# Attention: a new order of the parts of a step on three engines, and a TensorE loop of 16 units per turn in place of 4

### What does this kernel compute?

```python
h = h + _L0_attn_ref(_layernorm(h), Wq, Wk, Wv, Wo, bo)
# _L0_attn_ref:
q = (x @ Wq).reshape(B, T, H, D).transpose(0, 2, 1, 3)      # k and v likewise
wei = jnp.einsum('bhtd,bhsd->bhts', q, k) * scale
wei = wei + ALIBI_SLOPES[:, None, None] * rel[None, :, :]
wei = jnp.where(causal[None, None], wei, -jnp.inf)
wei = jax.nn.softmax(wei, axis=-1)
out = jnp.einsum('bhts,bhsd->bhtd', wei, v)
return out.transpose(0, 2, 1, 3).reshape(B, T, H * D) @ Wo + bo
```

### What does the change do?

Four edits, all in `attention`. TensorE does `project` first in a slot, and `query_rows` last. `weigh`, which took half of a unit's 16 blocks of probabilities at a time, takes a quarter (one PSUM bank of `pv_ps`), at slot 7 of the step before and at slots 0, 3 and 4. ScalarE and VectorE take their parts of a slot in another order: ScalarE evicts the projection ahead of the exponentials, and VectorE reduces the maxima of the head before (`maxima(a, p - 1)`) ahead of the projection's low half. TensorE's program has 16 steps written out, a loop of 16 units per turn (48 units), and four steps behind it; its tiles with four buffers are then indexed by `way % 4`. The other engines keep loops of four units.

```diff
                 # ScalarE
                     def values(k):
                         act.wait_ge(v_full, 2 * a.n + k + 1)
                         if later(2, 2):
-                            act.wait_ge(pv_full, 2 * a.n - 3 + k)
+                            act.wait_ge(pv_full, 4 * a.n - 6 + 2 * k)
...
-                    def invert(q):
-
-                        act.wait_ge(pv_full, 2 * c.n + q + 1)
+                    def log_sums(q):
+                        act.wait_ge(pv_full, 4 * c.n + 2 * q + 2)
                         if q or later(4, 1):
                             act.wait_ge(inv_done, 2 * c.n + q)
                         act.activation(log_sum[:], pv_ps[:, :, S:2 * S], ACT.Ln).then_inc(log_done, 1)
+
+                    def invert(q):
+
                         act.wait_ge(log_done, 2 * c.n + q + 1)
...
-                        if p == 2 and has(1, units):
-                            act.wait_ge(turned, n + 1)
-                            if later(1, 4):
-                                act.wait_ge(score_full, 8 * (n - 3))
-                            act.activation(x1[:, n.way], misc[:, 0:PT], ACT.Copy).then_inc(x1_done, 1)
+                        if p in (1, 5) and has(4, units):
+                            invert(p // 4)
+                        if projection(p, has):
+                            stage, h = projection(p, has)
+                            u = unit(stage)
+                            act.wait_ge(g_full, 8 * u.n + h + 1)
+                            if later(stage, 2):
+                                act.wait_ge(score_full, 8 * u.n - 11 + h // 2)
+                            act.activation(gs[:, u.parity, h], g_ps[:, 0:PT], ACT.Copy, scale=1.0 / WS).then_inc(g_high, 1)
                         if key_pair(p, has):
...
                             if later(stage, 1):
-                                act.wait_ge(pv_full, 2 * u.n - 1 + j // 4)
+                                act.wait_ge(pv_full, 4 * u.n - 3 + j // 2)
...
-                        if p == 1 and has(4, units):
-                            invert(0)
-                        if p == 3 and has(2, units):
+                        if p == 1 and has(1, units):
+                            act.wait_ge(turned, n + 1)
+                            if later(1, 4):
+                                act.wait_ge(score_full, 8 * (n - 3))
+                            act.activation(x1[:, n.way], misc[:, 0:PT], ACT.Copy).then_inc(x1_done, 1)
+                        if p == 2 and has(2, units):
                             values(0)
...
-                        if p == 5 and has(4, units):
-                            invert(1)
-                        if p == 6 and has(2, units):
+                        if p in (0, 4) and has(4, units):
+                            log_sums(p // 4)
+                        if p == 5 and has(2, units):
                             values(1)
...
                 # VectorE
+                    def maxima(u, h):
+                        dve.wait_ge(max_full, 8 * u.n + h + 1)
+                        dve.tensor_reduce(block_max[:, :, h, :], max_ps[:, :, 0:3 * T].rearrange("p b (k t) -> p b k t", k=3),
+                                          AX.X, ALU.max).then_inc(max_done, 1)
+
                     for p in range(slots):
+                        if p == 2 and has(1, units):
+                            dve.wait_ge(x1_done, n + 1)
+                            dve.tensor_tensor(x2[:, n.way], misc[:, 0:PT], x1[:, n.way], ALU.subtract).then_inc(x2_done, 1)
                         if p == 0 and has(3, units):
+                            maxima(b, NH - 1)
...
+                        if p == 1 and has(2, units) and later(2, 1):
+                            dve.wait_ge(row_max_done, 2 * a.n)
+                        if p and has(2, units):
+                            maxima(a, p - 1)
+                        if projection(p, has):
+                            stage, h = projection(p, has)
+                            u = unit(stage)
+                            dve.wait_ge(g_high, 8 * u.n + h + 1)
+                            low = gs[C:2 * C, u.parity, h]
+                            dve.scalar_tensor_tensor(out=low, in0=g_ps[C:2 * C, 0:PT], scalar=1.0 / WS, in1=low,
+                                                     op0=ALU.mult, op1=ALU.subtract).then_inc(g_low, 1)
...
+                        if p in (1, 5) and has(4, units):
+                            divide(p // 4)
...
-                        if has(2, units):
-                            dve.wait_ge(max_full, 8 * a.n + p + 1)
-                            if p == 0 and later(2, 1):
-                                dve.wait_ge(row_max_done, 2 * a.n)
-                            dve.tensor_reduce(block_max[:, :, p, :],
-                                              max_ps[:, :, 0:3 * T].rearrange("p b (k t) -> p b k t", k=3),
-                                              AX.X, ALU.max).then_inc(max_done, 1)
...
                 # TensorE
-                    def weigh(q):
-
-                        if q or later(4, 1):
-                            pe.wait_ge(heads_done, 2 * c.n + q)
-                        pe.wait_ge(v_done, 2 * c.n + q + 1)
-                        pe.wait_ge(blocks_added, 8 * c.n + 4 * q + 4)
+                    def weigh(stage, group):
+
+                        u, q = unit(stage), group // 2
+                        if q or later(stage, 1):
+                            pe.wait_ge(heads_done, 2 * u.n + q)
+                        pe.wait_ge(v_done, 2 * u.n + q + 1)
+                        pe.wait_ge(blocks_added, 8 * u.n + 2 * group + 2)
+                        bank = group % 2
+                        heads = [(j, 4 * bank + j, 4 * group + j) for j in range(4)]
                         for k in range(2):
-                            for h in range(NH):
-                                at, j = 8 * q + h, h % 4
+                            for j, h, at in heads:
...
                     for p in range(slots):
+                        if projection(p, has):
+                            project(*projection(p, has))
                         if key_pair(p, has):
                             key_rows(*key_pair(p, has))
                         if p == 0 and has(4, units):
-                            weigh(0)
+                            weigh(4, 1)
                         if p == 0 and has(3, units):
                             turn_maxima()
                         if p == 1 and has(1, units):
                             turn()
-                        if p == 3 and has(2, units):
+                        if p == 2 and has(2, units):
                             values(0)
+                        if p == 3 and has(4, units):
+                            weigh(4, 2)
                         if p == 4 and has(4, units):
-                            weigh(1)
+                            weigh(4, 3)
                         if p == 5 and has(2, units):
                             values(1)
+                        if p == 6 and has(4, units):
+                            out_project()
                         if p == 7 and has(4, units):
-                            out_project()
-                        if projection(p, has):
-                            project(*projection(p, has))
+                            turn_back()
+                        if p == 7 and has(3, units):
+                            weigh(3, 0)
                         if has(2, units):
                             query_rows(p)
-                        if p == 7 and has(4, units):
-                            turn_back()
-
-                run_steps(pe, units + 4, 8, units, step, ways=4)
+
+                run_steps(pe, units + 4, 16, units, step, ways=16)
```

More of the change, by code:

```diff
@@ L943, in step @@
                                .then_inc(squared_done, 1)
-                        if p == 5 and has(4, units):
-                            invert(1)
-                        if p == 6 and has(2, units):
+                        if p in (0, 4) and has(4, units):
+                            log_sums(p // 4)
+                        if p == 5 and has(2, units):
                             values(1)
-                        if p == 6 and has(0, units):
+                        if p == 6 and has(4, units):
+                            act.wait_ge(y_full, c + 1)
+                            if later(4, 1):
+                                act.wait_ge(back_full, c.n)
+                            act.activation(y[:], misc[:, 0:S], ACT.Identity, bias=g.y_bias[:, 2:3]).then_inc(y_done, 1)
+                        if p == 7 and has(0, units):
                             act.wait_ge(squares_done, f + 1)
@@ L995, in step @@
                                .then_inc(row_max_done, 1)
[L996 to L1000, removed]
+                        if p == 1 and has(2, units) and later(2, 1):
[9 more added lines that the diff above has]
```

(38 more changed lines are left out.)

### What did one profiled run look like?

The page is one execution under the profiler, slowest core; times in us unless marked ns, Lnnn a source line. Parts: engine busy times, 40 slices in busy tenths (PEclk is TensorE's granted clock), DMA queues, the critical chain, the costliest instruction groups (busy, mean ns, idle before and its releaser), DMA issues. The chain is left out here.

```text
span 3512.6 us, 79964 instructions
## 1 busy us (share of the span) xinstructions
PE 2762.7 (79%) x26641; PEld 1860.3 (53%) x26641; DVE 2252.3 (64%) x4740; ACT 1538.4 (44%) x3255; POOL 1797.9 (51%) x2178
## 2 busy tenths in 40 slices
PE   1000498898878888888888888888799999999998
PEld 1000374476436666666666666666455555555555
DVE  3444317814877766666666667667477777777776
ACT  0000016613655656555555556556333333333333
POOL 5777307812863444444434444444366666666666
PEclk8555699999999999999999999999799999999999
DMA  2000010010000000000000000000266566666655
GB/s 62 18 18 18 24 44 1 0 33 19 0 0 2 2 2 2 2 2 2 2 2 2 2 2 2 2 2 2 77 223 224 215 226 225 217 222 223 221 216 197
DMA packets 98651, 241.90 MB, mean 69 GB/s; under 512 B 46856, under 2 KB 62929, under 8 KB 98454
## 3 DMA queue, kind: packets, MB, share of 16 engines
q1 hardware_dynamic: 87002, 231.46, 18.6%
q0 software_dynamic: 8192, 6.63, 1.0%
q10 hardware_dynamic: 3260, 0.86, 0.1%
HBM read 230.04 MB, written 8.40 MB: 68 GB/s over the span
## 5 line engine op out<-in xcount | busy, mean ns | idle before, releaser
L866 POOL TENSOR_TENSOR a_probs<-a_probs 100x200 f32<-100x200 f32 x512 | 310.9, 607 | 825.8 <-ACT a_probs L932 825.7
L1290 POOL TENSOR_TENSOR m_weighted<-m_weighted,m_gate_bc 128x400 f32<-128x400 f32 x384 | 431.3, 1129 | 403.2 <-ACT m_weighted L1375 403.2
L1032 DVE SCALAR_TENSOR_TENSOR a_gs<-a_g_ps,a_gs 64x400 f16<-64x400 f32 x512 | 295.6, 577 | 409.5 <-ACT a_gs L968 403.5
L1437 DVE SCALAR_TENSOR_TENSOR m_weighted<-m_h,moe_neg_b,m_gate_bc 128x400 f32<-128x400 f32 x640 | 392.1, 630 | 220.2 <-PE m_h L1558 217.8
L523 PE MATMUL conv<-x_stream,circulant 100*100 (+1 forms) x1024 | 224.1, 395 | 349.2 <-PEq L261 342.7
L932 ACT ACTIVATE a_probs<-a_score_ps 100x600 f32<-100x600 f32 x512 | 343.2, 670 | 327.8 <-PE a_score_ps L1124 327.8
L1558 PE MATMUL m_h<-m_xt,moe_w_pairs 64*128 64x400 f32 x2048 | 457.2, 535 | 0.5
L1375 ACT ACTIVATE m_weighted<-m_h,moe_b_sb 128x400 f32<-128x400 f32 x384 | 227.5, 592 | 443.3 <-PE m_h L1558 443.1
L1038 DVE TENSOR_REDUCE a_block_max<-a_max_ps 100x6 f32<-100x600 f32 x512 | 401.1, 783 | 16.7 <-PE a_max_ps L1100 0.8
L1577 PE MATMUL m_y_ps<-m_weighted,moe_w_sb 128*64 128x200 f32 x4096 | 399.5, 337 | 0.0
L523 PEld LDWEIGHTS conv<-x_stream,circulant 100*100 100x100 f32 x1024 | 188.8, 187 | 384.0 <-issue 349.5
(11 more groups left out here) (179 smaller groups left out, 5300.3 us busy)
## 6 DMA issues: line engine op xcount, KB each, us to landing
m_gate_bc<-gate_dram SPq DMA_DIRECT2D x256, 800.0 KB, 4.1
circulant<-kernels SPq DMA_DIRECT2D x32, 312.5 KB
out<-m_result SPq DMA_DIRECT2D x64, 100.0 KB
found<-in_item_emb,index POOLq DMA_INDIRECT x256, 2.6
gate_dram<-m_gate_rows SPq DMA_DIRECT2D x64, 25.0 KB, 3.8
a_gs<-a_max_rows SPq DMA_DIRECT2D x64, 6.2 KB, 1.8
moe_w_sb<-in_w SPq DMA_DIRECT2D x1, 512.0 KB
moe_w_pairs<-in_w SPq DMA_DIRECT2D x2, 256.0 KB
```

The lines of the kernel that those rows point to most:

```text
L866: pool.tensor_tensor(blocks(j)[:, :, 3], blocks(j)[:, :, 1], blocks(j)[:, :, 2], ALU.add)\
L1032: dve.scalar_tensor_tensor(out=low, in0=g_ps[C:2 * C, 0:PT], scalar=1.0 / WS, in1=low, op0=ALU.mult, op1=ALU.subtract).then_inc(g_low, 1)
L1290: pool.tensor_tensor(weighted[:, e % 8], weighted[:, e % 8], gate_bc[:, e], ALU.mult)\
L1437: dve.scalar_tensor_tensor(out=weighted[:, s % 8], in0=h_ps[:, s % 4, 0:PT], scalar=g.moe_neg_b1[:, s:s + 1], in1=gate_bc[:, s], op0=ALU.m ...
```

### How long did it take before?

| what | us |
|---|---|
| time before, median of 3 (lowest, highest) | 3513.17 (3512.77, 3514.11) |
| the profiled execution: its own time | 3514.39 |
| the profiled execution: its span | 3512.6 |
| TensorE matmul busy | 2762.7 (79%) |
| VectorE busy | 2252.3 (64%) |
| ScalarE busy | 1538.4 (44%) |
| GpSimd busy | 1797.9 (51%) |
| first and last `key_rows` matmul of the attention stage | 1073.5 and 2492.4 |

### What happened to the run time?

Run time went down by 7.0%.

The kernel after takes 3266.46 us (median of 4, 3263.34 to 3269.38) against 3513.12 us of the kernel before in the same comparison: 246.7 us less, ratio 0.9297, 95% interval 0.9281 to 0.9313.

What follows compares the result with a forecast made beforehand. TensorE was taken to set the attention stage's pace, with short slot waits and a long stop per loop turn. The sum was 3513 - 70 (jumps) - 134 (waits) = 3309 us; predicted 3310 us, between 3235 and 3400.

Steps and rivals of the forecast that it cites:

- The jumps of TensorE's loop: Attention loop turns: 3.42 us stop plus 2.96 us slower slot, about 6.4 us each; eleven fewer save about 70 us.
- The waits in the slots: TensorE's attention waits for row maxima and low half, 2.8 us per unit; three quarters won, 2.1 us or 134 us.
- How the order does it: Attention slots: VectorE does waiting maxima while ScalarE evicts, ahead of the exponentials; two chains run side by side, within the 134 us.
- The weighing in four parts: TensorE's attention slots: two blocks of matmuls spread over four slots; no separate size given.
- Fresh waits: TensorE's values wait on two evictions after the transpose: 2.4 us per unit, 154 us, giving about 3597 us; slower 0.04.

### Why was the prediction right, and where its terms were off?

The prediction was 3310 us, between 3235 and 3400; the time is 3266.46 us. The main cause is the new order. It takes TensorE's waits out of a unit, which falls from 21.13 to 18.36 us, 175 us over the stage; with the new order alone the kernel took 3310.56 us. The long loop gives most of the rest: with it alone the kernel took 3454.93 us, 55 us less, and on top of the new order it took off 44 us (3310.56 to 3266.46 us).

- The jumps of TensorE's loop. The prediction priced a jump at 6.4 us, from one stop of 3.42 us and the slower slot behind it, and 11 jumps at 70 us. The 13 jumps of before lengthened their units by 73.9 us, 5.7 us each, and the two left by 10.0 us: 64 us. Right in kind, and a tenth too high, as one jump was read for all. Not all of the 64 us is the longer loop's: with the new order and the old loops the 13 jumps cost 50 us, so 24 us come from the order, which made each jump cheaper, and 40 us from the 11 jumps that are gone.
- The waits in the slots. The prediction read 2.8 us of waits per unit and took three quarters of it, 2.1 us or 134 us, since VectorE's uneven slots would give some back. This is the step that was mis-sized: all of it came, 2.77 us per unit. In the kernel after TensorE waits for no other engine in 340 us of the stage, and is busy in 84 of 85 us with VectorE at 72.
- How the order does it. The prediction said that VectorE now does the waiting maxima during ScalarE's eviction, where it used to do them behind the next low half. The traces show this overlap: from 1500 to 1840 us, by the timelines of both engines, the maxima ran beside an eviction for 47.0 of their 114.0 us (before, 4.1 of 94.0 us), and began 0.23 us behind their last matmul on the mean (before, 0.85 us). But VectorE alternates low half, maxima, low half in both kernels, so that its order of these two is not what does it. With TensorE's projection and ScalarE's eviction alone moved to the front, in the kernel before, the maxima already began 0.33 us behind their last matmul and TensorE's waits for them were gone; yet the unit was still 20.70 us, and the waits for the low half rose from 13.7 to 38.0 us in the same 340 us. What the prediction left out is VectorE's other work. 75.8 us of it stood between the maxima and the next low half in these 340 us before, inside the ring of projection, eviction, low half and next projection, and 12.8 us do so in the kernel after: it now stands behind the low half. With VectorE's low half in front as well, in the kernel before, the unit was 19.68 us.
- The weighing in four parts. It spreads TensorE's work over slots that are otherwise too short to cover the ring: with the four parts done two by two in the kernel after, TensorE waited for the low half again, 7.9 us in the 340 us, and the unit was 18.91 us, 0.55 us longer; with VectorE's low half put last as well it was 20.12 us.
- Fresh waits. The prediction's way to a slower kernel, 3597 us, was that the values wait for the two evictions of the transposed input, at 2.4 us per unit, a price that no row gave. In the kernel after they don't wait. With projection and eviction put last in it, TensorE did wait there, 72.0 us over the stage, and the kernel took 3589.33 us; that this is near 3597 us is luck, for in that kernel TensorE waited nearly as long for each of three other results of VectorE (57.8 to 70.6 us).

So the 2.77 us of a unit can be told in one sequence of kernels: 0.43 us for projection and eviction first (21.13 to 20.70), 1.02 us for the low half first (to 19.68), 0.77 us for the new slots of the values, inverses, divisions, normalised and transposed input and output projection (to 18.91, with the weighing still two by two and TensorE's loop long), 0.55 us for the quarters (to 18.36). The shares hold for this sequence alone: low half first is worth 1.02 us in the kernel before with the two moves, and 0.46 us in the kernel after. Which of the new slots makes the 0.77 us was not tried. The prediction's sum also left out the end of the stage, where about 7 us more were won.

### What carries over to other kernels?

Where engines share one buffer in a ring, look on each engine for what stands ahead of the ring's step, and move it behind; do it on all of them at once. Here the step moved on two engines without the third won 25 us, the whole change with those two put back lost 79 us, and the whole order won 200 us. The waits listed for the engine that sets the pace were a fair measure of what the order could give here (2.8 us read, 2.77 us won per unit), where the other engines had free time. Count a loop's jumps and read several of them, for their price varies: from 2.7 to 5.7 us in one kernel here.

### What did the runs show of the hardware?

A taken jump of TensorE's loop stopped it for 3.0 to 3.6 us in the kernel before, for 2.66 and 2.86 us in the kernel after, and for 6.09 and 6.87 us with the long loop in the old order. What the instruction queue moved during a stop (packets, MB, share), the kernel before from 1615.20 to 1618.60 us, then the long loop alone from 1677.90 to 1684.00 us:

```profile
q8 instruction: 1, 0.02, 2.4%
```

```profile
q8 instruction: 2, 0.03, 2.1%
```

In each of the 13 stops of before one packet of 16 KB begins 0.4 to 0.5 us behind the last matmul; in the two of the kernel after it begins 0.23 us ahead of the stop and 0.03 us into it. Both long stops hold two packets one behind the other, 3.2 and 3.8 us apart; why it took two there stays open. VectorE's loop in the kernel before, which jumps after the same units, shows no such stop: around the jump at 1615 us its operations follow at 1616.66, 1617.00 and 1617.08 us. A turn of that kernel's loops has some 2,100 matmuls and weight loads on TensorE and 184 operations on VectorE. The Trainium skill, "Runtime: NRT & Kernel Launch", section "Instruction fetch mechanics", says that a taken branch to a target outside the instruction window forces a fetch before execution goes on. The stops of TensorE agree, with a packet at the start of each, and no run here tells what window it is.

The clock behind a jump did not always fall. In the kernel before it did: the slot behind the jump at 1618.65 us, and the same slot of the next unit; the seventh number is the granted clock:

```profile
1618.65:1624.95 6.30, 6.30 (x65) 4.45 (x66) 0.00 (x0) 1.18 (x3) 1.10 (x2) 0.50 0.01 3
1642.78:1646.12 3.34, 3.34 (x68) 2.61 (x67) 2.13 (x6) 1.00 (x3) 1.69 (x3) 1.00 0.02 5
```

In the kernel with the new order alone both cases stand side by side. The first 3 us behind two of its jumps, with stops of 2.82 and 2.77 us:

```profile
1233.97:1236.97 3.00, 3.00 (x30) 2.30 (x34) 1.26 (x2) 1.17 (x2) 0.20 (x1) 0.50 0.02 5
1313.16:1316.16 3.00, 3.00 (x45) 2.32 (x46) 1.57 (x3) 2.00 (x5) 1.01 (x2) 1.00 0.02 5
```

TensorE was at the lower level (0.50, that is 1.2 GHz) behind the first, which lengthened its units by 5.7 us, and stayed at 2.4 GHz behind the second, which cost 2.8 us. Of the 13 jumps of this kernel, five kept the clock and cost 2.7 to 2.9 us, with stops of 2.63 to 2.84 us; the other eight cost 4.2 to 5.7 us, with stops of 2.54 to 2.91 us. So the lower clock took 1.3 to 2.9 us of a jump, a third to a half of its price, and in these runs the length of the stop does not tell whether it came.
